# Softmax attention: PSUM banks for maxima and scores split two and four in place of three and three

## What was changed

The maxima get two banks, the scores four. The rotation and the waits on the earlier use of a bank follow the two new counts; the list of work is the same. The total of eight PSUM banks is the same.

```diff
-        NB = 3
+        NM = 2
+        NS = 4
...
-        psM = [ps(f"psM{b}", [P, QB]) for b in range(NB)]
-        psS = [ps(f"psS{b}", [P, QB]) for b in range(NB)]
+        psM = [ps(f"psM{b}", [P, QB]) for b in range(NM)]
+        psS = [ps(f"psS{b}", [P, QB]) for b in range(NS)]
...
-        def used(at, count):
+        def used(at, count, banks):
 
-            return at - NB if at % count >= NB else at - at % count - 1 - (count - 1 - at % count) % NB
+            return at - banks if at % count >= banks else at - at % count - 1 - (count - 1 - at % count) % banks
...
-                            bank = psM[at % TAKES % NB]
-                            reach(pe, max_taken, n, TAKES, used(at, TAKES) + 1)
+                            bank = psM[at % TAKES % NM]
+                            reach(pe, max_taken, n, TAKES, used(at, TAKES, NM) + 1)
...
-                            reach(pe, probs_ready, n, UNITS, used(u, UNITS) + 1)
+                            reach(pe, probs_ready, n, UNITS, used(u, UNITS, NS) + 1)
                             first = span(q, i)
-                            slot = psS[u % NB]
+                            slot = psS[u % NS]
```

More of the change, by code:

```diff
@@ L1349, in group @@
                             first = span(q, i)
-                            nc.scalar.activation(probs[i % 2][j][:, r, first:QB], psS[u % NB][:, first:QB], ACT.Exp,
+                            nc.scalar.activation(probs[i % 2][j][:, r, first:QB], psS[u % NS][:, first:QB], ACT.Exp,
                                                  scale=SCALE).then_inc(probs_ready, 1)
@@ L1417, in group @@
                                 reach(dve, max_taken, n, TAKES, at - 1)
-                                nc.vector.tensor_tensor_reduce(masked[at % 2][:, 0:width], psM[at % TAKES % NB][:, 0:width],
+                                nc.vector.tensor_tensor_reduce(masked[at % 2][:, 0:width], psM[at % TAKES % NM][:, 0:width],
                                                                mask16[:, QB - width:QB], 1.0, -3.0e38, ALU.add, ALU.max,
@@ L1421, in group @@
                             else:
-                                nc.vector.reduce_max(piece_max[:, j, t, p:p + 1], psM[at % TAKES % NB][:, 0:width], AX_X).then_inc(max_taken, 1)
+                                nc.vector.reduce_max(piece_max[:, j, t, p:p + 1], psM[at % TAKES % NM][:, 0:width], AX_X).then_inc(max_taken, 1)
                             if t == TQ - 1 and p == q % NQ:
@@ L1432, in group @@
                             reach(dve, max_done, n, TAKES, at + 1)
-                            nc.vector.tensor_copy(shift[:], psM[at % TAKES % NB][0:HG * TQ, 0:P]).then_inc(shift_ready, 1)
+                            nc.vector.tensor_copy(shift[:], psM[at % TAKES % NM][0:HG * TQ, 0:P]).then_inc(shift_ready, 1)
                             reach(dve, shift_ready, n, NQ, q + 1)
```

## The program it belongs to

```python
attn = jnp.einsum('bqhd,bkhd->bhqk', q, k) * scale
attn = jnp.where(causal[None, None], attn, -jnp.inf)
attn = jax.nn.softmax(attn, axis=-1)
h = jnp.einsum('bhqk,bkhd->bqhd', attn, v)
```

## The kernel as it stood

| what | value |
|---|---|
| median of 3 runs | 1922.25 us (1911.39 to 1922.9) |
| the profiled execution | 1917.21 us, its span 1915.4 us |
| TensorE matmul busy | 1744.5 us (91%) |
| VectorE busy | 986.1 us (51%) |
| ScalarE busy | 753.5 us (39%) |
| GpSimd busy | 718.9 us (38%) |
| span of takes, first to last start | 463.4 to 1023.9 us |
| 640 to 780 us: TensorE, VectorE, ScalarE busy | 135.05, 101.16, 81.80 us of 140; granted clock 0.99 |

### Profiler output for the unedited kernel

One profiled execution on the slowest core, in us unless ns is written; L12 is line 12 of the kernel. 1 busy time (PEld: TensorE's weight loads), 2 busy tenths in 40 slices (PEclk: granted clock), 3 DMA queues, 4 the chain that ended last, 5 costly groups with the idle time before them and its releaser, 6 DMA issues. The chain is left out here.

```text
span 1915.4 us, 30654 instructions
## 1 busy us (share of the span) xinstructions
PE 1744.5 (91%) x10240; PEld 1251.9 (65%) x10241; DVE 986.1 (51%) x2149; ACT 753.5 (39%) x1378; POOL 718.9 (38%) x654
## 2 busy tenths in 40 slices
PE   6999996998999999999999686799999999999991
PEld 5888885996544444444444265587877878878780
DVE  5666555223777686686683278424244144241414
ACT  3222323331345655665666443324244144141411
POOL 2512222232247667666667556121222112121210
PEclk9999997998689999999999898899999999999996
DMA  6111112676022222122122075414252452424215
GB/s 221 51 50 47 36 45 91 209 206 185 22 54 58 55 67 64 48 67 69 41 70 80 28 222 154 150 33 161 37 163 36 157 163 40 159 39 153 39 28 187
DMA packets 126916, 181.24 MB, mean 95 GB/s; under 512 B 30714, under 2 KB 64250, under 8 KB 126682
## 3 DMA queue, kind: packets, MB, share of 16 engines
q1 hardware_dynamic: 86944, 100.30, 17.3%
q10 hardware_dynamic: 23994, 53.52, 7.9%
q0 software_dynamic: 15888, 26.31, 7.4%
HBM read 127.97 MB, written 52.09 MB: 94 GB/s over the span
## 5 line engine op out<-in xcount | busy, mean ns | idle before, releaser
L1386 POOL TENSOR_TENSOR sa_pair_sum<-sa_probs 128x512 f32<-128x512 f32 (+1 forms) x320 | 369.2, 1174 | 206.1 <-ACT sa_probs L1350 204.3
L1350 ACT ACTIVATE sa_probs<-sa_psS 128x512 f32<-128x512 f32 (+1 forms) x640 | 324.1, 562 | 269.1 <-PE sa_psS L1298 131.7
L1281 PE MATMUL sa_psM<-stack_k,stack_q 96*128 96x512 f32 (+3 forms) x640 | 277.0, 448 | 19.0 <-DVE sa_piece_max L1422 7.8
L1422 DVE TENSOR_REDUCE sa_piece_max<-sa_psM 128x1 f32<-128x512 f32 x384 | 249.0, 681 | 83.5 <-PE sa_psM L1281 82.8
L1298 PE MATMUL sa_psS<-stack_q,stack_k 97*128 97x512 f32 (+1 forms) x640 | 249.9, 399 | 10.8 <-DMA stack_q<-sa_shift 6.6
L1281 PEld LDWEIGHTS sa_psM<-stack_k,stack_q 96*128 96x128 f32 x640 | 128.3, 203 | 130.9 <-DVE sa_piece_max L1422 53.2
L2192 DVE TENSOR_TENSOR ex_inner<-ex_gate,ex_psU 128x512 f32<-128x512 f32 x72 | 49.2, 687 | 221.8 <-PE ex_psU L214 219.4
L1991 POOL DMA_INDIRECT ex_share<-shares_dram,ex_done_ids x35 | 34.6, 988 | 311.4 <-DMA ex_done_ids<-ids_dram 304.0
L1319 PE MATMUL sa_psO<-sa_probs,sa_v 128*32 128x512 f32 (+1 forms) x1280 | 147.7, 581 | 3.2 <-ACT sa_values L1364 2.7
L1298 PEld LDWEIGHTS sa_psS<-stack_q,stack_k 97*128 97x128 f32 x640 | 123.9, 194 | 39.7 <-ACT sa_probs L1350 16.5
L1418 DVE CUSTOM_DVE_ANT_0 sa_masked<-sa_psM,mask 128x128 bf16<-128x128 f32 (+3 forms) x256 | 121.1, 480 | 53.6 <-PE sa_psM L1281 50.3
(11 more groups left out here) (255 smaller groups left out, 3485.7 us busy)
## 6 DMA issues: line engine op xcount, KB each, us to landing
raw_g<-L_ffn_WgT_in ACTq DMA_DIRECT2D x7, 2048.0 KB
raw_u<-L_ffn_WuT_in ACTq DMA_DIRECT2D x7, 2048.0 KB
raw_d<-L_ffn_WdT_in ACTq DMA_DIRECT2D x7, 2048.0 KB
stack_k<-k_hi_dram SPq DMA_DIRECT2D x48, 128.0 KB
stack_q<-q_hi_dram SPq DMA_DIRECT2D x96, 64.0 KB
la_x<-L_attn_x_in SPq DMA_DIRECT2D x16, 256.0 KB, 2.7
la_x_res<-L_attn_x_in SPq DMA_DIRECT2D x16, 256.0 KB, 2.8
x_dram<-la_x SPq DMA_DIRECT2D x16, 256.0 KB, 2.0
```

The source lines that it names most:

```text
L1281: ins = nc.tensor.matmul(bank[:, 0:width], q_st[own][j][0:R, tile * P:(tile + 1) * P], k_st[own][j][0:R, p * QB:p * QB + width], start=Tru ...
L1350: nc.scalar.activation(probs[i % 2][j][:, r, first:QB], psS[u % NB][:, first:QB], ACT.Exp, scale=SCALE).then_inc(probs_ready, 1)
L1386: nc.gpsimd.tensor_tensor(pair_sum[i % 2][j][:, first:QB], probs[i % 2][j][:, 0, first:QB], probs[i % 2][j][:, 1, first:QB], ALU.add).then ...
L1422: nc.vector.reduce_max(piece_max[:, j, t, p:p + 1], psM[at % TAKES % NB][:, 0:width], AX_X).then_inc(max_taken, 1)
```

## Measured

The kernel now needs 3.2% more time.

The changed kernel is slower: 1979.43 us (median of 4 runs, 1977.39 to 1982.69) against 1922.58 us (1911.39 to 1924.71); the ratio is 1.0324, interval 1.0297 to 1.0352. The profiled execution took 1980.14 us with a span of 1978.4 us, 63.0 us more than the 1915.4 us of before. Matmul busy time is 1793.2 us (91%), VectorE 1001.7 us, ScalarE 765.7 us, GpSimd 722.4 us.

What follows compares the result with a forecast made beforehand. The prediction took TensorE's ordered path in the softmax stage as the bound. Its terms, 32 us in the runs plus about 5 in the opening less 4 from scores, gave about +33 us: 1955 us, range 1930 to 1980.

Steps and rivals of the forecast that it cites:

- TensorE is the ordered path: Softmax stage: loads ahead of maxima products idled 80.3 us for VectorE's reductions, those ahead of scores 16.5 for ScalarE's exponentials.
- the third take waits for the first reduction: Runs of eight maxima products (takes): TensorE ends a run one reduction later, some 0.55 us after subtracting slack.
- VectorE works on without a gap: Runs of maxima products in the softmax stage: with two banks VectorE's reductions continue without idling; no separate size given.
- 0.4 us a run in the mean, 32 us in all: Softmax stage: mean loss per run with two maxima banks, less where VectorE is saturated or masks slow TensorE.
- the bound of 0.55 us: Softmax stage: values start some 0.55 us later in each run; over 80 runs the bound is 44 us.
- The count of 80 runs: Softmax stage: four groups of 20 pairs taken as 80 runs of maxima products, giving a bound of 44 us.
- About 5 us in the opening: Opening of the softmax stage: bursts of maxima products at half clock add about 5 us.
- Scores give back 4 us: Scores products: the fourth bank returns at most 16.5 us of load idle, counted as 4 since takes pace them.
- The other side, 1906 us: Softmax stage: fourth score bank returns all 16.5 us, takes lose nothing visible; faster by over 1% had chance 0.07.

## Afterwards

### Why the prediction was right in direction and too small in size

The main cause is the lost third bank for the maxima. With two banks for the maxima and three for the scores the kernel took 1988.35 us against 1914.84 us before (ratio 1.0391), with the fourth score bank 1.0324. The prediction gave 1955 us, 33 us more; the medians grew by 57 us and the profiled spans by 63 us. Point by point:

- *TensorE is the ordered path, and a product waits more often for VectorE's banks than for ScalarE's.* Right. The loads' wait for VectorE nearly doubled, from 80.3 to 155.5 us, and the wait for ScalarE fell from 16.5 to only 11.0 us.
- *With two banks the third take waits for the first reduction; TensorE ends its run of eight takes one reduction later.* Right as a chain: in the run that was forecast from, the third take waited 0.52 us for the first reduction. But there values began 1.02 us later, not 0.55: the last take started 0.78 us later (4.79 us after the first take in place of 4.01), and values waited another 0.18 us for ScalarE's copy of the values before.
- *VectorE works on without a gap.* This step failed. It counted VectorE's reading alone as the time a bank is held. A bank is also held while its product is on the way. At full clock, in one run of the changed kernel's timeline, that is 0.53 us from the product's start to the reduction's (869.00 to 869.53), then 0.65 us of reading and the hand-over: 1.28 us until the third take's load at 870.28. Two banks so allow a take every 0.64 us, and VectorE reads one every 0.645: no slack is left, and a product that comes late leaves VectorE idle. Three allow one every 0.43 us, so VectorE finds a product ready. Over the whole stage VectorE waited for products before its unmasked reductions 122 times in place of 60. Inside the 40 runs of the two middle groups, after the run's first reduction, its waits over 0.15 us made 0.25 us a run in place of 0.03. With the 384 unmasked reductions cut to half their columns (0.42 in place of 0.68 us) two and four banks still took 1925.24 us against 1879.43 us for three and three, a price of 45.8 us. There a bank is taken for 1.02 us and two allow a take every 0.51 us, longer than the reading of 0.45, and VectorE waited 0.40 us a run against 0.15.
- *0.4 us a run in the mean, 32 us in all, as slack, saturated stretches and masks were to save part of the bound of 0.55 us.* The size was wrong, and so was the bound. The 65 pairs with takes after the opening lost 46 us, 0.71 each, where 0.4 gives 26; the 40 pairs of the two middle groups lost 0.66 each. If VectorE's added waits of 0.22 us lengthen a run by as much, an estimated 0.44 us is left for the reduction itself: near the 0.4, which left the gaps out. The count of 80 runs was also too high, as only 71 runs have takes.
- *About 5 us in the opening, where takes come in bursts at half clock.* This term was much too small. With 0.4 us for each of its six runs the forecast comes to 7 us there; the opening lost 21 us. The rows below this list are the timeline of the changed kernel in this stretch. A bank's turn from one take to the next but one is 1.58 us (488.22 to 489.80), and VectorE stands idle 0.68 us for a product. In the 20 us from the first scores product on, at a granted clock of 0.50 in both kernels, 44 matmuls were done in place of 60. The time at half clock grew as well, from 54 to 82 us for the same work. How the 21 us divide between the waits themselves and the longer half clock wasn't tried.
- *Scores give back 4 us.* The size agrees by luck, as the place was another: 4.4 us, all of it in the last pairs, which have no takes. From the end of takes to the last addition three score banks took 56.1 to 56.2 us in three kernels (61.2 in a fourth, which had more half clock there), and four took 51.7, or 50.1 with the halved reading. While takes run, the fourth score bank gave nothing: the kernel with two and three banks reached the second group 1.4 us earlier than the one with two and four.
- *The other side, 1906 us, with takes losing nothing as VectorE's idle time absorbs it.* Didn't occur. VectorE was busy 51% of the span in both kernels, and that share is no measure here: inside a run takes come every 0.47 us and a reduction takes 0.645, so VectorE is behind there, and most of its idle time lies between the runs.

```profile
488.22 1.01 PE L1282 MATMUL sa_psM<-stack_k,stack_q 96*128 96x512 f32 x2
...
489.05 0.69 DVE L1423 TENSOR_REDUCE sa_piece_max<-sa_psM 128x1 f32<-128x512 f32 x1 [0.68 <-PE sa_psM L1282]
...
489.80 0.80 PE L1282 MATMUL sa_psM<-stack_k,stack_q 96*128 96x512 f32 x1 [0.57 <-DVE sa_piece_max L1423]
```

By parts, then, 21 us in the opening and 46 us in the runs, less 4.4 us, make the 63 us; the forecast had 7, 26 and 3.6 us for runs that have no takes, less 4.

The price comes back in every run of takes and isn't only a lead lost at the start. With three maxima banks in the first group's list alone and three score banks the kernel took 1963.62 us: 24.7 us of the 73.5 came back, and each later group lost 13 to 16 us again.

The Trainium skill, page "Perfetto Trace Analysis", section "Matmuls", says that independent matmul groups should rotate through different banks so that their evacuation overlaps the next group's matmuls. The trace agrees, and shows that two are too few for the maxima here, as the third take then waits 0.52 us.

The Trainium skill, page "TensorE: Matmul & The Clock Gate", section "Single matmul latency", gives (398 + N) / 2.4 ns at full clock and (219 + N) / 1.2 ns at half for a single bf16 product, which for 512 columns makes an estimate of 0.38 and 0.61 us. The rows here show 0.53 us (869.00 to 869.53) and 0.83 us (488.22 to 489.05) from a product's start to the reduction that waits for it, for this product of fp32 words, the hand-over included; these measured times decide.

### What to carry to other kernels

Price a rotation of buffers by the whole turn of one buffer, from the product's start over its latency and the reader's time to the next product's start, divided by the number of buffers. Set that beside the producer's pace and the reader's own time for one buffer. Here the turn over two (0.64 us) left no slack against the reader (0.645 us) and the turn over three (0.43 us) left some, so the third buffer kept the reader fed, and also let the producer end each run about one reading earlier. That the reader was busy only 51% on average said nothing of it. Work it out at half clock too where a stage opens there, and give a bank to the stream whose waits the trace shows, not to both alike.

### What was not expected of the hardware

At half clock the number of banks decided far more than the length of the reading: in the 20 us from the first scores product on, all at a granted clock of 0.50, two banks did 44 matmuls, or 49 with the unmasked reading halved, and three did 60, or 64.

The granted clock came back later where TensorE waited more: where its 324 matmuls of the opening were drawn out from 93 to 114 us, the granted mean fell from 0.71 to 0.64, so the half clock lasted some 28 us longer.
